# Decay exponents of two state-space stages by transfers, and a first stage folded into the second

## What was changed

The prologue is gone: the rwkv stage loads x itself, pair by pair, and takes the moments once; the reciprocal root is taken of var * (1 + eps) + eps * eps, which is what two norms in a row come to. In both state-space stages cum is written once to device memory, and SyncE loads the rows of four units at a time, broadcast to all partitions, into a ring of three slots (768 KB a slot) in which the exponent is then taken in place; GpSimd adds the large negative number first, and the biases come from a transpose of cum. TensorE no longer makes these tiles, the bf16 parts and the selecting matrices are gone, and the two banks that come free go to the scores and the items. The ssm stage keeps its order but for a few slots; the mamba stage gets a list of items by unit, four banks for them, a ring of eight mixed tiles instead of four, two buffers of the gated tile, and its tail is spread over the two pairs behind.

```diff
@@ Norm @@
+    def find_scaled(self, dve, row_of, scale, shift):
+
+        for r in range(self.rows):
+            dve.bn_stats(self.parts[:, r, :], row_of(r))
+        dve.drain()
+        for r in range(self.rows):
+            dve.bn_aggr(self.moments[:, r, :], self.parts[:, r, :])
+        dve.drain()
+        dve.tensor_scalar(self.shifted[:], self.moments[:, :, 1], scale, shift, ALU.mult,
+                          ALU.add).then_inc(self.moments_ready, 1)
+        dve.drain()
...
@@ the first stage, removed @@
-def prologue(core, x_dram):
...
@@ ssm_block, sync @@
+            sp.wait_ge(cum_ready, 1)
+            home = sums_of.rearrange("i c e j k -> (i c e) j k")
+            rows = cum.rearrange("h (j t) -> h j t", j=2)
+            sp.dma_start(home[:, :, 0:SEQ], rows).then_inc(cum_kept, 16)
+            sp.dma_start(home[:, :, SEQ:SPAN], rows[:, :, P:SEQ]).then_inc(cum_kept, 16)
+            sp.wait_ge(cum_kept, 32)
+            for k in range(QUADS):
+                i, c, j, e = place(k * QUAD)
+                if k >= RING:
+                    sp.wait_ge(mixer_done, (k - RING + 1) * QUAD)
+                sp.dma_start(decay[:, k % RING],
+                             sums_of[i, c, e:e + QUAD, j, :].partition_broadcast(P)).then_inc(sums_in[k % RING], 16)
...
@@ ssm_block, gpsimd @@
+            def mask(k):
+
+                if k < QUADS:
+                    pool.wait_ge(sums_in[k % RING], 16 * (k // RING + 1))
+                    diagonal = decay[:, k % RING, :, 0:SEQ].rearrange("p r (b k) -> p r b k", k=P)
+                    pool.tensor_tensor(diagonal, diagonal,
+                                       future[:].unsqueeze(1).unsqueeze(1).broadcast_to([P, QUAD, 2, P]),
+                                       ALU.add).then_inc(masked, 1)
...
@@ ssm_block, tensor @@
-            def fade(n):
-
-                i, c, j, e = place(n)
-                bank = dbank[n % 2]
-                wait_from(pe, decay_done, n - 1)
-                pe.matmul(bank[:, 0:SPAN], pick[:, (i % 2) * HEADS + c * EACH + e, :], parts[:, i // 2, j, :], start=True,
-                          stop=False)
-                pe.matmul(thirds(bank[:, 0:SEQ]), ident16[:], future[:].unsqueeze(1).broadcast_to([P, 2, P]),
-                          start=False, stop=True).then_inc(decay_up, 1)
...
-                fade(n)
-                fade(n + 1)
...
-            pe.wait_ge(parts_ready, 1)
-            for q in range(COUPLES):
-                for t in range(PT):
-                    last = pe.matmul(ybank[:, (q * PT + t) * ROWS:(q * PT + t + 1) * ROWS],
-                                     parts[:, q, t // 2, (t % 2) * P:(t % 2 + 1) * P], unpick[:], start=True, stop=True)
+            pe.wait_ge(cum_ready, 1)
+            for t in range(PT):
+                last = pe.transpose(ybank[:, t * P:(t + 1) * P], cum[:, t * P:(t + 1) * P], core.ident[:])
...
@@ ssm_block, scalar @@
-                act.wait_ge(decay_up, n + 1)
-                wait_from(act, mixer_done, n - RING + 1)
-                row = (i % 2) * HEADS + c * EACH + e
-                act.activation(from_first(decay[:, n % RING, :]), from_first(dbank[n % 2][:, 0:SPAN]), ACT.Exp,
-                               bias=starts[:, i // 2, 2 * j, row:row + 1])
-                act.activation(from_second(decay[:, n % RING, :]), from_second(dbank[n % 2]), ACT.Exp,
-                               bias=starts[:, i // 2, 2 * j + 1, row:row + 1]).then_inc(decay_done, 1)
+                act.wait_ge(masked, n // QUAD + 1)
+                row = (i * CH + c) * EACH + e
+                own = decay[:, n // QUAD % RING, n % QUAD, :]
+                act.activation(from_first(own), from_first(own), ACT.Exp, bias=starts[:, 2 * j, row:row + 1])
+                act.activation(from_second(own), from_second(own), ACT.Exp,
+                               bias=starts[:, 2 * j + 1, row:row + 1]).then_inc(decay_done, 1)
...
@@ ssm_block, vector @@
-            flat16 = part16[:].rearrange("h j t -> h (j t)")
-            for part in range(3):
-                dve.tensor_copy(flat16, cum)
-                dve.drain()
-                for q in range(COUPLES):
-                    to, of = slice(32 * part, 32 * part + ROWS), slice(q * ROWS, (q + 1) * ROWS)
-                    dve.tensor_copy(parts[to, q, :, 0:SEQ], part16[of])
-                    dve.tensor_copy(parts[to, q, :, SEQ:SPAN], part16[of, :, P:SEQ])
-                if part < 2:
-                    dve.tensor_tensor(cum, cum, flat16, ALU.subtract)
-                dve.drain()
-            dve.sem_inc(parts_ready, 1)
+            dve.sem_inc(cum_ready, 1)
...
@@ mamba_block, order of the items @@
+        def items_of(i, u):
+
+            found = {0: [(i + 1, "x", 0), (i + 1, "x", 1)], 1: [(i + 1, "bc", 0)], 2: [(i + 1, "conv", 1)],
+                     4: [(i + 1, "gate", 0)], 5: [(i + 1, "gate", 1)], 6: [(i + 1, "turn_x", 0), (i + 1, "turn_x", 1)],
+                     7: [(i - 1, "out", 0)]}.get(u, [])
+            if i == PAIRS - 1:
+                found = [(i - 1, "out", 0)] if u == 2 else []
+            return [item for item in found if item[0] >= 0]
+
+        ahead = [(0, "x", 0), (0, "x", 1), (0, "conv", 1), (0, "bc", 0), (0, "gate", 0), (0, "gate", 1), (0, "turn_x", 0),
+                 (0, "turn_x", 1)]
+        order = ahead + [item for i in range(PAIRS) for u in range(UNITS) for item in items_of(i, u)] + [(PAIRS - 1, "out", 0)]
         turn_of = {item: n for n, item in enumerate(order)}
...
@@ mamba_block, sync @@
+            sp.wait_ge(cum_ready, 1)
+            home = sums_of.rearrange("i h j k -> (i h) j k")
+            rows = cum[:].rearrange("h (j t) -> h j t", j=2)
+            sp.dma_start(home[:, :, 0:SEQ], rows).then_inc(cum_kept, 16)
+            sp.dma_start(home[:, :, SEQ:SPAN], rows[:, :, P:SEQ]).then_inc(cum_kept, 16)
+            sp.wait_ge(cum_kept, 32)
+            for k in range(QUADS):
+                if k >= RING:
+                    sp.wait_ge(mixer_done, (k - RING + 1) * HEADS)
+                sp.dma_start(decay[:, k % RING],
+                             sums_of[k // 2, :, k % 2, :].partition_broadcast(P)).then_inc(sums_in[k % RING], 16)
...
@@ mamba_block, gpsimd (mask(k) as above, with HEADS for QUAD) @@
+            mask(0)
+            mask(1)
             for i in range(PAIRS):
-                tail.of_branch.power(pool, i)
-                tail.of_x.power(pool, i)
+                if i > 1:
+                    tail.of_branch.power(pool, i - 2)
+                mask(2 * i + 2)
+                mask(2 * i + 3)
+                if i == PAIRS - 1:
+                    tail.of_x.power(pool, i - 2)
+                    tail.of_branch.power(pool, i - 1)
+                    tail.of_x.power(pool, i - 1)
+                elif i > 1:
+                    tail.of_x.power(pool, i - 2)
+            tail.of_branch.power(pool, PAIRS - 1)
+            tail.of_x.power(pool, PAIRS - 1)
...
@@ mamba_block, tensor @@
-            def fade(n):
-
-                i, u = divmod(n, UNITS)
-                j, h = divmod(u, HEADS)
-                bank = dbank[n % 2]
-                wait_from(pe, decay_done, n - 1)
-                pe.matmul(bank[:, 0:SPAN], pick[:, i * HEADS + h, :], parts[:, j, :], start=True, stop=False)
-                pe.matmul(thirds(bank[:, 0:SEQ]), ident16[:], future[:].unsqueeze(1).broadcast_to([P, 2, P]),
-                          start=False, stop=True).then_inc(decay_up, 1)
...
             for n in range(ALL):
                 i, u = divmod(n, UNITS)
-                if n + 2 < ALL:
-                    fade(n + 2)
                 if u % 2 == 0 and n > 0:
                     mix(n // 2 - 1)
-                more = i + 1 < PAIRS
-                if u == 0 and more:
-                    item(i + 1, "x", 0)
-                    item(i + 1, "x", 1)
-                elif u == 1:
-                    if i > 0:
-                        item(i - 1, "out", 0)
-                    if more:
-                        item(i + 1, "conv", 1)
-                elif u == 2:
+                if u == 1:
                     scores(i, 1)
-                    if more:
-                        item(i + 1, "bc", 0)
-                elif u == 3 and more:
-                    item(i + 1, "gate", 0)
-                    item(i + 1, "gate", 1)
-                elif u == 6 and more:
-                    item(i + 1, "turn_x", 0)
-                    item(i + 1, "turn_x", 1)
+                elif u == 5 and i + 1 < PAIRS:
                     scores(i + 1, 0)
+                for at in items_of(i, u):
+                    if at[1] == "conv":
+                        item(*at, steps=(0, 1))
+                    else:
+                        item(*at)
+                if u == 3 and i + 1 < PAIRS:
+                    item(i + 1, "conv", 1, steps=(2, 3))
             mix(ALL // 2 - 1)
...
@@ mamba_block, vector @@
                 blend(n)
-                more, has_tail = i + 1 < PAIRS, i > 0
```

(185 more changed lines are left out.)

173 lines of the change are left out of this document (53 added, 120 removed).

## The program it belongs to

```python
# stream, at the start: a layernorm, then the first layer's own pre-norm of the result
x = _layernorm(x)                                 # eps 1e-5
x = _ln(x, ln_pre_w, ln_pre_b)                    # eps 1e-5, first line of the rwkv layer
...
# "ssm": 16 heads of 16 channels, 64 states
delta = softplus(dt + delta_param)
a_bar = exp(-delta * abs(dt))
def step(h, inp):
    a_t, x_t, b_t, c_t = inp
    h = a_t[:, :, None, None] * h + x_t[..., None] * b_t[:, :, None, :]
    return h, einsum('bhds,bhs->bhd', h, c_t)
...
# "mamba": 4 heads of 64 channels, 64 states, B and C shared by the heads
dt = softplus(dt_raw + dt_bias)
A_bar = exp(-exp(A_log) * dt)
_, states = associative_scan(_binary_op, (A_bar, Bh * dt * xh), axis=1)
y = einsum('bthpn,bthn->bthp', states, Ch)
```

## The kernel as it stood

| what | value |
|---|---|
| median of 3 runs | 4114.89 us (4113.83 to 4119.49) |
| the profiled execution | 4125.14 us, its span 4123.3 us |
| granted TensorE clock, whole span | 0.867 of full speed |
| busy: PE, DVE, ACT, POOL | 3069.1, 2254.6, 2040.9, 1260.0 us |
| ssm decay tiles: first and last exponent start | 2493.1 and 2992.6 us |
| mamba decay tiles: first and last exponent start | 3397.8 and 3565.8 us |
| GpSimd product of 128x512 f32 in the ssm stage (L1595) | 1264 ns each |
| transfer wave_toeplitz, 2048 KB, from issue to landing | 8.0 us |
| transfer moe_sorted_rows, 512 KB, from issue to landing | 6.3 us |
| transfer ssm_pick, 768 KB, from issue to landing | 7.2 us |

### One profiled run, no edit

One profiled execution on the slowest core, in us unless ns is written; L12 is line 12 of the kernel. 1 busy time (PEld: TensorE's weight loads), 2 busy tenths in 40 slices (PEclk: granted clock), 3 DMA queues, 4 the chain that ended last, 5 costly groups with the idle time before them and its releaser, 6 DMA issues. The chain is left out here.

```text
span 4123.3 us, 57382 instructions
## 1 busy us (share of the span) xinstructions
PE 3069.1 (74%) x16110; PEld 2062.2 (50%) x16173; DVE 2254.6 (55%) x6018; ACT 2040.9 (49%) x4823; POOL 1260.0 (31%) x1277
## 2 busy tenths in 40 slices
PE   2556995576963868886788868899929639678698
PEld 1114773354961545654565534555529614454576
DVE  4875884530134676664878844554521356686344
ACT  3445662421643268885888836556506425301132
POOL 1001221114033166662766610100033440155000
PEclk9878997876986689998999989999959859888699
DMA  1441002131841000000000000000038510000000
GB/s 31 69 77 26 10 5 72 41 106 46 227 124 43 1 22 1 1 0 22 1 1 0 1 23 1 1 1 1 1 115 230 156 29 1 2 0 0 22 0 20
DMA packets 143358, 158.04 MB, mean 38 GB/s; under 512 B 23681, under 2 KB 108914, under 8 KB 142578
## 3 DMA queue, kind: packets, MB, share of 16 engines
q1 hardware_dynamic: 128434, 132.52, 11.9%
q0 software_dynamic: 8192, 16.79, 1.3%
q10 hardware_dynamic: 6528, 6.29, 1.0%
HBM read 104.16 MB, written 39.87 MB: 35 GB/s over the span
## 5 line engine op out<-in xcount | busy, mean ns | idle before, releaser
L2934 POOL TENSOR_TENSOR local_size<-local_size,local_half_powers 128x8 f32<-128x8 f32 x128 | 256.3, 2003 | 200.2 <-DVE local_size L3000 196.1
L2638 PE MATMUL bank<-local_wqkv,local_shifted 128*128 128x512 f32 x384 | 210.2, 639 | 59.1 <-DVEq L2992 25.5
L886 ACT ACTIVATE moe_hid<-bank,moe_record 128x128 f32<-128x128 f32 x640 | 182.4, 369 | 85.9 <-PE bank L793 79.8
L1110 DVE TENSOR_TENSOR moe_outs<-bank,moe_record 128x128 f32<-128x128 f32 x160 | 46.3, 291 | 317.2 <-PE bank L806 301.5
L107 POOL TENSOR_TENSOR branch_norm_shifted<-branch_norm_moments,eps 128x4 f32<-128x4 f32 x48 | 9.5, 198 | 661.5 <-DVE branch_norm_moments L100 661.4
L1899 DVE TENSOR_TENSOR ssm_mixer<-ssm_decay,bank 128x384 f32<-128x384 f32 x256 | 131.4, 550 | 129.4 <-PE bank L1687 77.6
L926 POOL DMA_INDIRECT moe_found<-moe_sorted_outs,moe_slots x128 | 122.7, 959 | 236.4 <-DMA moe_sorted_outs<-moe_outs 163.2
L2822 ACT ACTIVATE local_probs<-bank,local_peak 128x128 f32<-128x128 f32 x512 | 181.7, 378 | 9.9 <-issue 8.3
L806 PE MATMUL bank<-moe_seconds,moe_hid 128*128 x1280 | 181.1, 287 | 5.4 <-ACT moe_hid L886 2.6
L793 PE MATMUL bank<-moe_rows_t,moe_record 128*128 128x128 f32 x1280 | 181.2, 288 | 0.0
L2926 POOL TENSOR_TENSOR local_turned_part<-local_raw,local_tables 128x512 f32<-128x512 f32 x128 | 165.6, 1293 | 28.6 <-ACT local_raw L2801 27.3
(11 more groups left out here) (608 smaller groups left out, 8582.1 us busy)
## 6 DMA issues: line engine op xcount, KB each, us to landing
moe_record<-in_moe_records_dram SPq DMA_DIRECT2D x160, 322.0 KB
moe_sorted_rows<-moe_found SPq DMA_DIRECT2D x20, 512.0 KB, 6.3
moe_rows_in<-moe_sorted_rows SPq DMA_DIRECT2D x80, 128.0 KB
moe_sorted_outs<-moe_outs SPq DMA_DIRECT2D x80, 128.0 KB
rwkv_kept<-rwkv_keep SPq DMA_DIRECT2D x8, 768.0 KB, 15.0
rwkv_gate<-rwkv_kept SPq DMA_DIRECT2D x8, 512.0 KB, 3.6
moe_seconds<-in_moe_records_dram SPq DMA_DIRECT2D x16, 256.0 KB, 4.0
rwkv_values<-rwkv_sent_v ACTq DMA_DIRECT2D x16, 128.0 KB
```

The costliest lines, as they stand in the source:

```text
L886: last = act.activation(hid[:, k % 2, f, :], hbank[k % 2][:, f * UNIT:(f + 1) * UNIT], ACT.Gelu_apprx_tanh, bias=record[:, k, B1 + f:B1 + ...
L2638: pe.matmul(bank[:], shifted[:, at, t * P:(t + 1) * P], wqkv[:, part * INNER:(part + 1) * INNER], start=True, stop=True).then_inc(a_up, 1)
L2934: pool.tensor_tensor(part, part, half_powers[:], ALU.pow).then_inc(scaled, 1)
```

## On the chip

New time over old: 0.9602, so faster.

The changed kernel took 3951.23 us (median of 8 runs, 3940.46 to 3972.6) against 4115.98 us (median of 8, 4108.39 to 4125.01): a ratio of 0.9602, 95% interval 0.9581 to 0.9624. That is 165 us less, where 206 were forecast. The profiled execution took 3951.96 us, its span is 3950.2 us.

A forecast was written before the change was run, and what follows sets the result against it. TensorE was taken to bound the ssm and mamba stages, with VectorE setting mamba's pace afterwards. Gains add up across barriers: 4115 - 52 (start) - 125 (ssm) - 33 (mamba) + 4 (ahead of stages) = 3909 us, range 3865 to 3955.

The forecast's parts named there:

- The start: Start of the rwkv stage: first statistics wait only for the first pair's load, 4 to 5 us; about 52 us off.
- The ssm stage: Ssm stage, bounded by TensorE: without two products, 1.45 us a unit instead of 1.95, a gain of 125 us.
- The step of the prediction that failed: Ssm stage: TensorE, busy 93.28 us of 100 against ScalarE's 56.90 and VectorE's 49.29, was taken as the bound.
- The sum: Ssm stage: the two products' 83.3 and 72.9 us plus 29.3 us idle before them, 185 us of a 500 us stage.
- an overrated term: Ssm stage: the time TensorE gets back from the two products that go, 83.3 and 72.9 us by their durations.
- The case for the other side: Ssm broadcasts: 9.4 us a load, 12 us per four units, 770 us instead of 500, kernel about 4,330 us; slower 0.03.
- The mamba stage: Mamba stage: 54 us go from TensorE, VectorE with its drains sets the pace; 33 of 170 us gained, later tails included.
- Ahead of the stages: Before each state-space stage: store, first load and mask, some 10 us, replace splitting and selecting-matrix loads; 4 us lost in all.

## Looking back

### Why the total was nearly right and its main reason was not

**The start.** Forecast: 52 us, since the first statistics of the rwkv stage would wait only for one pair's load. VectorE began them at 3.61 us instead of 57.28: 53.7 us, of which 50.5 were left where the ssm stage began. Right.

**The ssm stage.** (A stretch of exponents, below, runs from a stage's first exponent to its last, in one profiled execution.) Forecast: 125 us, because TensorE loses two products a unit, 83.3 + 72.9 us with 29.3 us of idle time ahead of them, and then meets ScalarE. Measured: 100.4 us on the stretch of exponents (499.5 to 399.1). The direction holds, the mechanism doesn't. With the products left out of the kernel before, and nothing else changed, the stretch fell to 483.1 us only, 16.4 us, though a product of one column stood in for them (26.6 us in all); without it and without the waits between TensorE and ScalarE as well, to 465.1 us in a profiled execution that was short for that kernel (4058.5 us, median 4079.9). The changed kernel with three banks for the scores instead of four took 482.3 us on that stretch, though it has no products, no such waits and all the transfers. **The main cause of the gain, though not the only one, is that the banks in which the exponents' tiles were made came free, and one of them became the fourth bank of scores: given up alone, it costs 83.2 of the 100.4 us, and 79 us of the whole kernel (4030.3 against 3951.2 us).**

TensorE makes the scores of units n+2 and n+3 together, while VectorE blends units n and n+1 and then does its other items (convolution steps, norms, copies). With three banks the scores of n+3 need the blend of n, and that one stands behind VectorE's items of the slot before; with four they need only the blend of n-1, which stands ahead of those items. So with three banks VectorE's items stand between TensorE and its next scores. That showed as 57 waits of 59.9 us in all, against 10 of 33.8 us with four banks.

The step of the prediction that failed is the one from TensorE's 93.28 us of 100 busy to TensorE's own work as the limit: busy time by the profile isn't work that can't be compressed. With three banks and no products it was still busy 422 us for the matmuls that took 365 us with four, since the products of the scores came further apart and overlapped less (those of 256 columns covered 150.7 us instead of 103.2, at 462 ns each instead of 442). The granted clock was 0.89 there and 0.94 here. No run separates its share; an estimate bounds it: 482.3 us at 0.89 are 429 us at full clock and 399.1 us at 0.94 are 375, so at least 54 of the 83 us are not the clock's.

The Trainium skill says in "Perfetto Trace Analysis", section "Matmuls", that independent groups of matmuls should rotate through different PSUM banks, so that ScalarE and VectorE empty one while the next group runs. The runs agree, and add that going from three to four was worth 83 us here.

**The two causes need each other.** With the new banks, two products of the old shapes put back cost 63.8 us (462.9 against 399.1), and TensorE was busy 64.1 us more: here its own work did set the pace. With the old banks, taking them out gained 16.4 us, or 34.4 with their waits. So neither part alone brought much: either half leaves a stretch of 463 to 484 us, both together give 399.

**The size of TensorE's share.** The sum took the durations of the products as TensorE's time. They overlap: four of them that last 1.19 us by their rows took 0.64 us of the engine, and put back they cost 250 ns a unit, not 631. The 156 us were 64 us of TensorE, or 72 by the distance between their starts in the kernel before. The kernel's 3951 us lie inside the forecast range of 3865 to 3955 us (3909 was the likeliest), 4 us from its end, by luck: an overrated term stood in for one that was missing, the banks, which the forecast didn't price though the change hands them on.

**What was feared.** In the changed kernel the new feed hardly set the pace. The loads of 768 KB landed in 4.8 us, the mask took 2.13 us, ScalarE waited 6.9 us for it in the whole stage. With the mask cut to 8 of 1024 elements the stretch shrank by 3 us; with each load made twice (8.4 us to landing) it grew by 27 us. So the loop of three slots has some room, but not much. Nor is the feed shown to be free: with the old share of the banks the changed kernel's stretch was 484.1 us, no shorter than the 483.1 us of the kernel before without the products, and 19 us longer than with the waits gone too (465.1). What of that is the exponents' (497 and 388 ns instead of 474 and 375), the mask's or the few moved slots' wasn't separated. The case for the other side, a stage bound by transfers and a kernel at about 4,330 us, would have needed a loop of 12 us for four units; here load and mask take 7 us, and a load runs while the two slots ahead are in use.

**The mamba stage.** Forecast: 33 us, from 54 us of TensorE's time, with VectorE setting the pace. Measured: 32.6 us on the stretch of exponents, but 25.0 on the stage, for VectorE had blends and the tails of two pairs left behind the last exponent: 32.1 us from there to the next stage instead of 23.1. Here too banks made the gain: with two banks for the items instead of four the stage took 233.6 us, against 211.2 in the changed kernel and 236.2 before. TensorE then waited 22.6 us for VectorE to empty an item's bank, and not at all with four. The kernel before, with two banks too, had waited only 3.2 us for its items' banks: the new order of the items needs the four, and what the order alone is worth isn't known. The ring of eight mixed tiles made no difference (stretch 135.6 with four tiles, 135.4 with eight). Leaving the products out of the kernel before took 13.7 us off this stretch.

**Ahead of the stages.** Forecast: a loss of 4 us for both. Measured from the first transfer to the first exponent: 40.7 to 37.0 us in the ssm stage and 45.1 to 43.7 us in mamba, a gain of 5. So the splitting into three parts and the loads of the selecting matrices had cost more than the store, the first load and the mask.

### What to carry to other kernels

An engine that is 93% busy is not shown to be limited by its own work: before its instructions are priced, ask how far ahead of its consumer its buffers let it run, above all when it works in groups of two with three buffers. To price matmuls that go, take the distance between the starts of successive ones, not the sum of their durations. When a change frees PSUM banks, count what is done with the banks as a part of its own; here giving one back cost 83 us of a stretch, and putting the work back 64.

### What the runs showed of the hardware

GpSimd's mask (128x1024 f32, 2.13 us, in SBUF) held up VectorE's instructions that met it, by their kind. A sum of two SBUF operands (x and branch, 128x512) took 1541 ns on average instead of 692 with the mask cut to 8 elements a slot, the convolution's steps 960 instead of 746, the scaling of branch rows 537 instead of 341. The blend, one operand of which is in PSUM, stayed at 550 ns, the copy out of PSUM at 690, and the batch statistics, with one SBUF operand, at 281. The averages hide that a few instructions waited for the whole of the mask. Such a sum beside a mask, and one that met none:

```profile
2626.68 2.13 POOL L1581 TENSOR_TENSOR ssm_decay<-ssm_decay,ssm_future 128x1024 f32<-128x1024 f32 x1 [4.84 <-DMA ssm_decay<-ssm_sums_of]
...
2626.89 2.47 DVE L163 TENSOR_TENSOR x<-x,branch 128x512 f32<-128x512 f32 x1
...
2831.21 0.69 DVE L163 TENSOR_TENSOR x<-x,branch 128x512 f32<-128x512 f32 x1
```

The first began 0.21 us after the mask and ended 0.55 us after it (2629.36 against 2628.81): it didn't run beside it at a lower rate, it ran behind it. A scaling of a branch row that began with a mask (2520.40 us) likewise took 2.20 us instead of 0.34. The Trainium skill says in "GPSIMD Engine Reference", section "Key points", that GpSimd shares its SBUF interfaces with VectorE and contends with instructions in a 2-port mode or with two SBUF inputs. The trace agrees for those with two SBUF inputs; in which mode the scaling ran, it doesn't show.

An exponent in place in SBUF took 497 ns for 256 columns and 388 ns for 128; out of PSUM it had taken 474 and 375 (medians of 256 each).

Loads of 768 KB, each row of 1.5 KB read by all 128 partitions, landed in 4.8 us beside the ssm stage (121 GB/s on average over the stretch). With a second such load in flight they landed in 8.4 us, at 231 GB/s on average.
